# Cross attention with 8-wide heads: the leftover query rows get one key stack of 99 rows

## The chip, the cores and the metric

The kernel runs on one core of a Trainium2 chip. The metric is the device time of one execution in microseconds (us). TensorE (PE) multiplies matrices out of SBUF into PSUM, ScalarE (ACT), VectorE (DVE) and GpSimd (POOL) work element by element, and SyncE (SP) here issues nearly all DMA transfers. The engines run side by side and are ordered by semaphores alone.

## The reference

Four transformer blocks in a row work on x of shape (8, 100, 128): 8 batches of 100 queries, 128 features. All attend to the same context of shape (8, 1444, 96). Blocks 0, 2 and 3 have a cross attention with 16 heads that are 8 features wide, block 1 one with 64-wide heads. The 8-wide one computes, for each batch:

```python
q = (x @ w_q + b_q).reshape(B, T, H, HD).transpose(0, 2, 1, 3)      # T = 100, H = 16, HD = 8
k = (enc @ k_w + k_b).reshape(B, S, H, HD).transpose(0, 2, 1, 3)    # S = 1444
v = (enc @ v_w + v_b).reshape(B, S, H, HD).transpose(0, 2, 1, 3)
attn = softmax(einsum('bhtd,bhsd->bhts', q, k) * HD ** -0.5)        # block 3: masked by enc_mask first
ca = einsum('bhts,bhsd->bhtd', attn, v)
x = x + ca @ out_w + out_b
```

Everything is float32.

## The kernel before

**Stages.** The three 8-wide cross attentions are stages n = 0, 1, 2 of the same code, called by `pipeline(eng, step, n)` on every engine. A stage has steps i = -1 to 8. In step i the kernel prepares batch i+1 (keys, values, queries), finds the row maxima of batch i, and computes the weights and output of batch i-1. All steps are written out, and each engine runs its instructions in the order of the program. Step -1 only prepares batch 0 and starts its maxima; step 0 does not have an output yet; step 8 has only the output.

**Stacks.** Keys and queries are split in a high and a low part so that float32r matmuls keep the accuracy. `kh` and `kl` [128, 1444] hold all 16 heads' keys of a batch, 8 rows for each head. The 16 heads are four groups g of four heads. For each group a key stack `Kcat[p][:, g, :]` has 128 rows: 32 of kh, 32 of kh again, 32 of kl, then rows of ones (96 and 97 meet the row maximum of the queries, 98 the mask). `Qbd[p][:, g, :]` has the queries of that group, 4 heads x 100 = 400 columns, made block-diagonal by `mask4`. Both have three buffers.

**Units.** The first pass computes scores only for their row maxima: the 1,600 query rows of a batch are cut in tiles of 128, and the 1,444 keys in three parts of 482, 482 and 480, so a batch has 39 units. Units 0 to 35 are one matmul each: three full tiles of 128 of the 400 columns of a group. Each group leaves 16 columns, the last 16 queries of its last head. They are put together to a tile of 64 rows, units 36 to 38. Since the four groups have different key stacks, such a unit takes four matmuls that add up in PSUM, with the other groups' columns of `Qleft` zero (line 480). VectorE reduces each unit to a maximum (line 670).

**The order in a step.** Step i has 39 slots s. Slots 0 to 29 hold units 9 to 38 of batch i, slots 30 to 38 units 0 to 8 of batch i+1. In between lie the second pass (48 score matmuls of line 569 with 48 exponentials of ScalarE, line 635), the products with the values (line 612), four key projections at slots 3, 7, 11, 15 and three value projections at 19, 23, 27. At slot 33 the row maxima are turned; VectorE splits them (`nmTh8`, `nmTl8`), and SP loads them into rows 96 and 97 of Qbd (line 727, "mrow"). TensorE waits for that load (`mrow_loaded8`) before it begins step i+1:

```python
            if out:
                wait(pe, "mrow_loaded8", go, 32)
            for s in range(UNITS):
```

**SP's queue.** In a step SP issues, in this order: twelve transfers of 32 rows x 1444 columns from kh and kl into Kcat (line 719), as soon as the keys are there; the next context load into `ctxT8` (line 703) when the value projections are through; the two mrow transfers when VectorE has split the maxima. ScalarE may overwrite `kh` with the first key of the next step only when the transfers out of it have landed (`act_key`).

**POOL** builds Qleft and the four Qbd of the next batch (lines 684, 689), and in stage 2 issues the transfer of the mask row into Kcat (line 697). The first unit of a batch in stage 2 waits for it (`mask_loaded`).

**Queries.** `qr_pe`, `qr_act` and `qr_dve` make the queries of all batches before step -1, each of four groups in its three parts, in `QR` [128, 4, 800]. The outputs go to `O8`, which is another name for `YS` [128, 4, 800]; y, xc and sq of the layer norm lie in YS too.

## Time and profile before

| | |
|---|---|
| median of 3 runs | 2246.67 us (2244.6 to 2251.06) |
| the profiled execution, its own time | 2248.16 us |
| its span, first to last instruction | 2246.3 us |
| mean granted TensorE clock | 0.97 of full speed |
| instructions | 38773 |

The span is what the views of the trace show; 1.9 us lie around it. Matmuls are pipelined: the duration of one is longer than the distance to the next, so a matmul's cost is read from the start of one to the start of the next.

### The profile page before, as it was taken

What the parts mean: (1) busy time and instruction counts of PE and PEld (TensorE: products, weight loads), DVE (VectorE), ACT (ScalarE), POOL (GpSimd) and SP (SyncE); (2) the same over time, 40 slices, a digit from 0 to 9 for tenths busy, and PEclk for the clock granted to TensorE, in tenths of its full rate; (3) what the DMA queues carried; (4) which work ended last, traced back from release to release, by engine and by line L of the source; (5) the groups of instructions that cost most, each with busy time, mean ns of one, the idle gap of its engine ahead of it and who ended that gap; (6) DMA issues with size and microseconds to landing.
All of it is one profiled execution on the core that took longest, in us unless ns stands there. A gap on an engine that the chain in (4) does not pass through costs nothing.

```text
span 2246.3 us, 38773 instructions
## 1 busy us (share of the span) xinstructions
PE 2114.3 (94%) x15128; PEld 1495.6 (67%) x15128; DVE 1309.0 (58%) x2373; ACT 1191.6 (53%) x3220; POOL 384.4 (17%) x300
## 2 busy tenths in 40 slices
PE   6999999899899999999999988999999988999998
PEld 4666665555677777777765666666656666666665
DVE  5676761252577777777752656766723556666651
ACT  1456565471566666666642624565650631655654
POOL 5000100031221212121101650101000652001000
PEclk9999999999999999999999988999999998999999
DMA  3424211101000000000001024233100004242210
GB/s 91 92 51 91 61 41 39 52 1 31 21 22 12 11 22 22 12 21 1 1 1 49 1 60 98 53 70 81 41 2 32 1 21 91 51 100 53 64 28 8
DMA packets 21076, 89.92 MB, mean 40 GB/s; under 512 B 5882, under 2 KB 6686, under 8 KB 20510
## 3 DMA queue, kind: packets, MB, share of 16 engines
q1 hardware_dynamic: 20638, 87.25, 15.9%
q8 instruction: 121, 1.98, 0.4%
q14 instruction: 61, 0.50, 0.1%
q0 software_dynamic: 256, 0.19, 0.0%
HBM read 33.33 MB, written 0.41 MB: 15 GB/s over the span
## 4 chain that ended last, share of the span: by engine, by line
PE 76%; DVE 10%; ACT 6%; DMA 3%; issue 2%; SPq 1%; POOL 1%; ACTq 0%; DVEq 0%; POOLq 0%
PE PS L569 10%; PE PS L304 9%; PE PS L1045 9%; PE PS L1063 9%; PE PS L612 9%; PE PS L1030 6%; PE PS L477 5%; DVE mx L670 4%; ACT PT L635 3%; PE PS L328 3%; PE PS L508 3%; PE PS L489 3%; PE PS L480 2%; PE PS L755 2%; PE PS L775 1%
## 5 line engine op out<-in xcount | busy, mean ns | idle before, releaser
L670 DVE TENSOR_REDUCE mx<-PS 128x1 f32<-128x482 f32 (+1 forms) x936 | 562.4, 648 | 266.5 <-PE PS L477 170.4
L635 ACT ACTIVATE PT<-PS 128x400 f32<-128x400 f32 (+1 forms) x1152 | 503.5, 517 | 332.4 <-PE PS L569 331.9
L569 PE MATMUL PS<-Qbd,Kcat 128*128 128x400 f32 (+1 forms) x1152 | 403.4, 390 | 20.3 <-ACT PT L635 17.0
L477 PE MATMUL PS<-Kcat,Qbd 128*128 128x482 f32 (+1 forms) x864 | 368.2, 443 | 18.3 <-DMA Kcat<-kl 9.1
L569 PEld LDWEIGHTS PS<-Qbd,Kcat 128*128 128x128 f32 (+1 forms) x1152 | 213.5, 187 | 159.0 <-ACT PT L635 111.5
L1118 DVE TENSOR_REDUCE mx<-PS 128x1 f32<-128x482 f32 (+3 forms) x312 | 205.3, 658 | 151.6 <-PE PS L1045 150.9
L1086 ACT ACTIVATE P<-PS,shift 128x482 f32<-128x482 f32 (+1 forms) x288 | 189.4, 658 | 75.6 <-DVE shift L1122 75.6
L612 PE MATMUL PS<-PT,Vaug 128*32 128x200 f32 (+1 forms) x4608 | 227.8, 338 | 0.0
L1093 ACT ACTIVATE Ph<-PS 128x512 fp32r<-128x512 f32 (+4 forms) x312 | 178.9, 576 | 86.2 <-PE PS L1030 85.9
L1127 DVE TENSOR_TENSOR Pl<-PS,Ph 128x512 fp32r<-128x512 f32 (+4 forms) x312 | 205.3, 660 | 10.2 <-ACT Ph L1093 9.4
L477 PEld LDWEIGHTS PS<-Kcat,Qbd 128*128 128x128 f32 x864 | 164.5, 195 | 64.5 <-issue 24.9
L1063 PE MATMUL PS<-Ph,nhl 128*96 128x512 f32 (+1 forms) x576 | 182.6, 398 | 2.8 <-DVE Pl L1127 2.3
L612 PEld LDWEIGHTS PS<-PT,Vaug 128*32 128x32 f32 (+1 forms) x4608 | 135.4, 110 | 71.0 <-ACT PT L635 25.5
L1030 PE MATMUL PS<-const,P 128*128 128x128 f32 (+1 forms) x1152 | 173.0, 272 | 0.0
L1030 PEld LDWEIGHTS PS<-const,P 128*128 128x128 f32 (+1 forms) x1152 | 139.8, 137 | 43.4
L328 PEld LDWEIGHTS PS<-const 128*128 128x128 f32 x852 | 121.6, 206 | 54.5 <-DVE mx L670 18.6
L328 PE MATMUL PS<-const 128*128 128x112 f32 x852 | 136.5, 298 | 17.2 <-DVE BIG L840 4.0
L1045 PE MATMUL PS<-ch,Qh 96*128 96x482 f32 (+3 forms) x312 | 144.2, 462 | 4.2 <-ACT P L1086 4.2
L852 ACT ACTIVATE Pe<-PS,smx 100x100 f32<-100x100 f32 x384 | 125.9, 390 | 23.4 <-DVE srec L834 22.8
L684 POOL TENSOR_TENSOR Qleft<-QR,const 128x64 fp32r<-128x64 f32 x24 | 7.0, 291 | 682.3 <-PE PS L569 647.1
L1045 PE MATMUL PS<-ch,Ql 96*128 96x482 f32 (+3 forms) x312 | 118.5, 380 | 0.0
L1045 PE MATMUL PS<-cl,Qh 96*128 96x482 f32 (+3 forms) x312 | 118.5, 380 | 0.0
(155 smaller groups left out, 2921.4 us busy)
## 6 DMA issues: line engine op xcount, KB each, us to landing
Kcat<-kh SPq DMA_DIRECT2D x192, 180.5 KB, 3.8
Kcat<-kl SPq DMA_DIRECT2D x96, 180.5 KB, 5.1
ctxT<-in_ctxT SPq DMA_DIRECT2D x24, 541.5 KB, 4.2
raw<-in_ctxN SPq DMA_DIRECT2D x8, 576.0 KB, 3.6
raw<-in_ctxT SPq DMA_DIRECT2D x8, 541.5 KB, 4.2
WF<-in_wf SPq DMA_DIRECT2D x1, 4096.0 KB, 12.3
W<-in_w SPq DMA_DIRECT2D x1, 2688.0 KB, 9.0
W<-in_w SPq DMA_DIRECT2D x1, 1664.0 KB, 7.9
```

The source lines that it names most:

```text
L304: ins = pe.matmul(dst, lhsT, part, start=(i == 0), stop=(i == len(terms) - 1))
L328: pe.matmul(PS[:, bank, 0:112], ident, const[:, 0:112], start=True, stop=True, skip_group_check=True)
L477: last = pe.matmul(out, Qbd[r][:, t // 3, q0:q0 + 128], Kcat[r][:, t // 3, part], start=True, stop=True)
L569: pe.matmul(PS[0:TC[c], 4 + k % 3, 0:GQ], Kcat[po][:, g, TO[c]:TO[c] + TC[c]], Qbd[po][:, g, :], start=True, stop=True).then_inc(sem("st8" ...
L612: last = pe.matmul(PS[32 * j:32 * j + 32, 7, 2 * S * s:2 * S * (s + 1)], Vaug[po][0:TC[c], VW * c + 17 * pr:VW * c + 17 * pr + 32], pt_of( ...
L635: act.activation(pt_of(c)[0:TC[c], GQ * g:GQ * (g + 1)], PS[0:TC[c], 4 + k % 3, 0:GQ], ACT.Exp, scale=S8).then_inc(sem("exp8"), 1)
L670: dve.tensor_reduce(mx8[0:rows, u // 3, u % 3:u % 3 + 1], PS[0:rows, u % 3, 0:MC[u % 3]], AX.X, ALU.max).then_inc(sem("max_read8"), 1)
L1030: last = pe.transpose(PS[0:TC[c], 4 + u % 2, at + 128 * j:at + 128 * j + r], p1_of(bb, 4 * g + j)[0:r, TO[c]:TO[c] + TC[c]], ident[0:r, 0:r])
L1045: last = pe.matmul(PS[0:rows1(i), bank1(b, s), 0:MC[s % 3]], ql[:, g % 2, q], cc[p][:, part1(s % 3)], start=(a == 0), stop=(a == 2))
L1063: last = pe.matmul(PS[0:C, 6 + g % 2, 0:width1(g)], n[bb % 2][0:TC[c], c, :], x_[0:TC[c], u % 2, at:at + width1(g)], start=(c == 0 and a = ...
L1118: dve.tensor_reduce(mx1[0:r, i, s % 3:s % 3 + 1], PS[0:r, bank1(b, s), 0:MC[s % 3]], AX.X, ALU.max)\
L1127: last = dve.tensor_tensor(Pl[0:rows, u % 2, lo:hi], PS[0:rows, 4 + u % 2, lo:hi], Ph[0:rows, u % 2, lo:hi].bitcast(F32), ALU.subtract)
```

## The change

The four heads of the leftover queries get a key stack of their own, `Kleft` [99 rows, 1444]: 8 rows of kh for each of the four heads, the same again, 8 rows of kl each, then the rows for the maximum and the mask. A leftover unit is then one matmul. `Kleft` has two buffers, and twelve small transfers (8 rows x 1444 columns) fill one in each step, on SP, between the transfers into Kcat and the context load. The leftover queries must stand in the same rows: thirteen transfers in step -1 of each stage gather them from QR into `qleft` [99, 8 batches, 16], in pieces of 16 columns, and POOL multiplies that by `mask4`. QR is no longer a buffer of its own: group g of the queries lies in `YS[:, (g + 1) % 4, :]`, where the outputs are written later, batch by batch. The context load of batch 1 moves ahead of the transfers into Kleft; those of later batches stand behind them. The mask goes to Kcat and to Kleft, with one semaphore that the first unit of a batch waits for.

```diff
-        QR = sb("QR", [128, 4, N], F32R, e8c)
-        Qleft = [sb(f"Qleft{p}", [128, 320], F32R, e8c) for p in range(3)]
+        Qleft = [sb(f"Qleft{p}", [128, 64], F32R, e8c) for p in range(3)]
+        Kleft = [sb(f"Kleft{p}", [128, T], F32R, e8c) for p in range(2)]
+        qleft = sb("qleft", [128, B, 16], F32, e8c)
...
-            ctx_loaded8=16, kcat_loaded=192, mrow_loaded8=32, mask_loaded=16,
+            ctx_loaded8=16, kcat_loaded=192, mrow_loaded8=32, mask_loaded=32, kleft_loaded=192,
...
+        def QR(g):
+            return YS[:, (g + 1) % 4, :]
...
 def pe_unit8(pe, n, u, g, r, first, second):
+            if u == 3 * QT - 3:
+                wait(pe, "qbd_built", g, 5)
+                wait(pe, "kleft_loaded", g, 192)
+                pe.wait_ge(sem("ones_left"), 2 * (n + 1))
             if u == 0:
-                wait(pe, "qbd_built", g, 5)
+                wait(pe, "qbd_built", g, 4)
...
-                for a in range(4):
-                    last = pe.matmul(out, Qleft[r][:, 64 * a:64 * a + 64], Kcat[r][:, a, part],
-                                     start=(a == 0), stop=(a == 3))
+                last = pe.matmul(out, Qleft[r][0:99, :], Kleft[(g - 1) % 2][0:99, part], start=True, stop=True)
...
 def act_key(act, gp, k, bank):
             wait(act, "kcat_loaded", gp, 0)
+            wait(act, "kleft_loaded", gp, 0)
...
 def pool_iter8(pool, n, i, r, prep, mxs, out):
-                pool.tensor_tensor(Qleft[pp][:, :].rearrange("p (g e) -> p g e", e=80)[:, :, 0:16],
-                                   QR[:, :, bass.ds((i + 1) * S + 84, 16)].bitcast(F32),
-                                   mask4[:, 3:4].unsqueeze(2).broadcast_to([128, 4, 16]), ALU.mult)\
-                    .then_inc(sem("qbd_built"), 1)
                 for g in range(4):
                     pool.tensor_tensor(Qbd[pp][:, g, :].rearrange("p (j q) -> p j q", j=4),
-                                       QR[:, g, cols(i + 1)].bitcast(F32).unsqueeze(1).broadcast_to([128, 4, S]),
+                                       QR(g)[:, cols(i + 1)].unsqueeze(1).broadcast_to([128, 4, S]),
                                        mask4.unsqueeze(2).broadcast_to([128, 4, S]), ALU.mult)\
                         .then_inc(sem("qbd_built"), 1)
+                if i == -1:
+                    pool.wait_ge(sem("qleft_in"), 16 * 13 * (n + 1))
+                    settle(pool)
+                pool.tensor_tensor(Qleft[pp][0:99, :].rearrange("p (g e) -> p g e", g=4),
+                                   qleft[0:99, i + 1, :].unsqueeze(1).broadcast_to([99, 4, 16]),
+                                   mask4[0:99, :].unsqueeze(2).broadcast_to([99, 4, 16]), ALU.mult)\
+                    .then_inc(sem("qbd_built"), 1)
                 if n == 2:
                     if not isinstance(i, int) or i >= 0:
-                        pool.wait_ge(sem("mask_loaded"), 16 * (i + 1))
+                        pool.wait_ge(sem("mask_loaded"), 32 * (i + 1))
+                        settle(pool)
+                    if i >= 1:
+                        wait(pool, "smax8", gp - 2, UNITS)
                         settle(pool)
                     pool.dma_start(Kcat[pp][98:99, :, :], cmask_d[bass.ds(i + 1, 1), :, :].bitcast(U8))\
                         .then_inc(sem("mask_loaded"), 16)
+                    pool.dma_start(Kleft[(i + 1) % 2][98:99, :], cmask_d[bass.ds(i + 1, 1), 0, :].bitcast(U8))\
+                        .then_inc(sem("mask_loaded"), 16)
...
 def sp_iter8(sp, n, i, r, prep, mxs, out):
...
-            if prep and i + 2 < B:
+            if i == -1:
+                sp_context(sp, n, 1)
+            if prep:
+                if i >= 1:
+                    wait(sp, "smax8", gp - 2, UNITS)
+                    settle(sp)
+                for part, src in enumerate((kh, kh, kl)):
+                    for g in range(4):
+                        row = 32 * part + 8 * g
+                        sp.dma_start(Kleft[(i + 1) % 2][row:row + 8, :].bitcast(F32), src[32 * g + 24:32 * g + 32, :].bitcast(F32))\
+                            .then_inc(sem("kleft_loaded"), 16)
+                if i == -1:
+                    sp.wait_ge(sem("qr_split"), 4 * (n + 1))
+                    settle(sp)
+                    for part in range(3):
+                        for g in range(4):
+                            row = 32 * part + 8 * g
+                            sp.dma_start(qleft[row:row + 8, :, :], left_of(QR(g)[32 * part + 24:32 * part + 32, :]))\
+                                .then_inc(sem("qleft_in"), 16)
+                    sp.dma_start(qleft[96:99, :, :], left_of(QR(0)[96:99, :])).then_inc(sem("qleft_in"), 16)
+            if i >= 0 and i + 2 < B:
                 sp_context(sp, n, i + 2)
...
 def ones_v(n):
                 for p in range(3):
                     pool.memset(Vaug[p][:, :], 1.0).then_inc(sem("ones_v"), 1)
-                    pool.memset(Qleft[p][:, :].bitcast(F32), 0.0).then_inc(sem("zero_q"), 1)
...
+                for p in range(2):
+                    pool.memset(Kleft[p][96:128, :].bitcast(F32), 1.0).then_inc(sem("ones_left"), 1)
+                    pool.wait_ge(sem("ones_left"), 2 * n + p + 1)
```

The lines of `sp_iter8` follow the twelve transfers into Kcat; `ones_v` is POOL's work at the start of a stage. `left_of(ap)` takes the last 16 of each 100 columns. In `qr_dve` the two instructions write `QR(g)` in place of `QR[:, g, :]`.

## Rows read from the trace of the kernel before

**Rows 1.** The page: busy time of each engine, share, instructions.
```profile
PE 2114.3 (94%) x15128; PEld 1495.6 (67%) x15128; DVE 1309.0 (58%) x2373; ACT 1191.6 (53%) x3220; POOL 384.4 (17%) x300
```
**Rows 2.** Windows: length, busy PE, PEld, DVE, ACT, POOL, granted clock, DMA, GB/s.
```profile
63.50:66.00 2.50, 0.25 (x1) 0.28 (x2) 0.96 (x3) 0.00 (x0) 0.00 (x0) 1.00 1.00 231
66.00:74.00 8.00, 6.78 (x25) 4.82 (x25) 6.71 (x12) 0.00 (x0) 0.00 (x0) 0.58 0.07 17
74.00:82.00 8.00, 7.92 (x53) 5.62 (x53) 4.56 (x8) 5.19 (x12) 0.00 (x0) 0.78 0.00 0
114.90:155.20 40.30, 39.40 (x371) 27.12 (x365) 27.21 (x50) 24.02 (x57) 3.54 (x5) 1.00 0.30 71
```
**Rows 3.** Line 480, the whole span: its matmuls, and who waited for them.
```profile
L480 PE MATMUL PS<-Kcat,Qleft x288: 372/379/470, 60.3 to 2179.8; 128*64 128x482 f32 x96, 128*64 128x480 f32 x48
...
  DVE mx L670: 95.6, 72
```
**Rows 4.** Timeline of SP in step 1: start, us, line, transfer, count.
```profile
91.09 5.41 SPq L719 DMA_DIRECT2D Kcat<-kh  x8
96.61 2.44 SPq L719 DMA_DIRECT2D Kcat<-kl  x4
102.92 0.33 SPq L703 DMA_DIRECT2D ctxT<-in_ctxT  x1
112.27 0.63 SPq L727 DMA_DIRECT2D Qbd<-nmTh  x1
112.95 0.60 SPq L727 DMA_DIRECT2D Qbd<-nmTl  x1
```
**Rows 5.** Timeline of TensorE: Kcat awaited in step 0, heads of steps 1, 2, 3.
```profile
65.75 0.45 PE L477 MATMUL PS<-Kcat,Qbd 128*128 128x482 f32 x1 [2.39 <-DMA Kcat<-kl]
...
72.89 0.77 PE L477 MATMUL PS<-Kcat,Qbd 128*128 128x482 f32 x1 [0.47 <-DMA Qbd<-nmTl]
...
114.92 0.19 PEld L477 LDWEIGHTS PS<-Kcat,Qbd 128*128 128x128 f32 x1 [0.15 <-DMA Qbd<-nmTl]
...
155.21 0.48 PE L477 MATMUL PS<-Kcat,Qbd 128*128 128x482 f32 x1
```
**Rows 6.** Timeline of TensorE in step 2: leftover units, then a plain one.
```profile
144.05 1.02 PE L480 MATMUL PS<-Kcat,Qleft 128*64 128x482 f32 x4
144.91 0.34 PE L569 MATMUL PS<-Qbd,Kcat 128*82 128x400 f32 x1
...
146.93 1.04 PE L480 MATMUL PS<-Kcat,Qleft 128*64 128x480 f32 x4
147.80 0.34 PE L569 MATMUL PS<-Qbd,Kcat 128*82 128x400 f32 x1
147.98 0.38 PE L477 MATMUL PS<-Kcat,Qbd 128*128 128x482 f32 x1
148.19 0.52 PE L569 MATMUL PS<-Qbd,Kcat 128*82 128x400 f32 x2
```
**Rows 7.** Timeline at the head of stage 2: SP, POOL, TensorE.
```profile
1857.56 0.58 SPq L703 DMA_DIRECT2D ctxT<-in_ctxT  x1
...
1858.93 0.29 POOL L684 TENSOR_TENSOR Qleft<-QR,const 128x64 fp32r<-128x64 f32 x1 [11.96 <-DVE QR L428]
...
1862.41 0.67 POOL L697 DMA_DIRECT2D Kcat<-in_cmask  x1
...
1865.86 0.58 PE L477 MATMUL PS<-Kcat,Qbd 128*128 128x482 f32 x1 [2.04 <-POOL Qbd L689]
```
**Rows 8.** DMA queues, 91.8 to 102 us (Kcat of step 1): packets, MB, share.
```profile
DMA packets 550, 2.16 MB, mean 212 GB/s; under 512 B 176, under 2 KB 176, under 8 KB 550
...
q1 hardware_dynamic: 550, 2.16, 99.1%
```
**Rows 9.** The page: a DMA issue over 128 rows, KB, us to landing.
```profile
WF<-in_wf SPq DMA_DIRECT2D x1, 4096.0 KB, 12.3
```
**Rows 10.** DMA queues, 70 to 74 us (the two mrow transfers of step 0).
```profile
DMA packets 16, 0.01 MB, mean 3 GB/s; under 512 B 8, under 2 KB 16, under 8 KB 16
```
**Rows 11.** DMA queues, 102.9 to 107.5 us (one context load).
```profile
q1 hardware_dynamic: 112, 0.55, 41.4%
```
**Rows 12.** DMA busy tenths, 29 to 38 us in 40 slices of 0.225 us.
```profile
DMA  9998999797999797699178999960000000000000
```
**Rows 13.** Timeline of ScalarE in step 0: the first key of batch 1.
```profile
44.63 0.47 ACT L495 ACTIVATE kh<-PS 128x361 fp32r<-128x361 f32 x1 [11.96 <-PE PS L489]
```

More of the change, by code:

```diff
@@ L201, in build @@
         OWNER = dict(
-            sync="ctx_loaded8 kcat_loaded mrow_loaded8 ctx_loaded1 cn_loaded",
+            sync="ctx_loaded8 kcat_loaded kleft_loaded mrow_loaded8 ctx_loaded1 cn_loaded",
             tensor="kproj vproj smax8 nmT8 st8 pv8 sums8 bcast8 scored1 turned1 pv1 bcast1 self_scores self_turned self_pv",
@@ L424, in qr_dve @@
                 gone(dve, f"qr{n}_{g}")
-                dve.tensor_copy(QR[:, g, :], qf[g % 2]).then_inc(sem("qr_high"), 1)
+                dve.tensor_copy(QR(g).bitcast(F32R), qf[g % 2]).then_inc(sem("qr_high"), 1)
                 dve.wait_ge(sem("qr_high"), 4 * n + g + 1)
-                dve.scalar_tensor_tensor(QR[:, g, :], QR[:, g, :].bitcast(F32), bcol("negsel"), qf[g % 2],
+                dve.scalar_tensor_tensor(QR(g).bitcast(F32R), QR(g), bcol("negsel"), qf[g % 2],
                                          ALU.mult, ALU.add).then_inc(sem("qr_split"), 1)
@@ L698, in pool_iter8, with left_of @@
                         .then_inc(sem("mask_loaded"), 16)
+                    pool.dma_start(Kleft[(i + 1) % 2][98:99, :], cmask_d[bass.ds(i + 1, 1), 0, :].bitcast(U8))\
+                        .then_inc(sem("mask_loaded"), 16)
+        def left_of(ap):
+            return ap.rearrange("p (b q) -> p b q", q=S)[:, :, 84:S]
         def sp_context(sp, n, b):
@@ L1476, in ones_v @@
                     pool.memset(Vaug[p][:, :], 1.0).then_inc(sem("ones_v"), 1)
-                    pool.memset(Qleft[p][:, :].bitcast(F32), 0.0).then_inc(sem("zero_q"), 1)
-                pool.wait_ge(sem("zero_q"), 3 * (n + 1))
+                pool.wait_ge(sem("ones_v"), 3 * (n + 1))
                 for p in range(3):
@@ L1485, in _ @@
             pool.wait_ge(sem("const_in"), 16)
-            pool.wait_ge(sem("zero_q"), 3)
             pool.wait_ge(sem("qr_split"), 4)
@@ L1498, in _ @@
             ones_v(1)
-            pool.wait_ge(sem("zero_q"), 6)
             pool.wait_ge(sem("qr_split"), 8)
@@ L1507, in _ @@
             ones_v(2)
-            pool.wait_ge(sem("zero_q"), 9)
             pool.wait_ge(sem("qr_split"), 12)
```

## The prediction

> **What bounds the kernel now.** The program has three 8-wide stages, here 0, 1 and 2; each runs steps i = -1 to 8. I first read the engine totals [rows 1]: TensorE counts as busy for 94% of the span, the next engine for 58%. A share of the whole span proves nothing for one stage, so I read one steady step by windows [rows 2]: in 40.3 us TensorE is busy 39.4, VectorE 27.2 and ScalarE 24.0, at full clock. TensorE sets the pace of steps 1 to 7. The row of the touched line [rows 3] then shows who wants the work that goes: 288 matmuls, and VectorE waited 95.6 us for them, 72 times. So matmuls taken away there are worth their TensorE time, as long as no other wait ends later at the head of a step.
>
> The head of a step is the place to look. SP loads the row maxima into Qbd (the "mrow" transfers, line 727), and TensorE waits for both before anything else in the next step. In step 1 SP issued them at 112.27 and 112.95 [rows 4], and TensorE went on at 114.92 [rows 5], its weight load having idled 0.15 for exactly this. So mrow and TensorE arrive almost together now. Whatever makes mrow later costs in full.
>
> **What the change takes away.** A unit of leftover rows takes four matmuls: from 144.05 to 144.91 and from 146.93 to 147.80, 0.87 us to the next matmul, while a one-matmul unit takes 0.21 (147.98 to 148.19) [rows 6]. Contraction over 99 rows in place of 128 leaves the 482 columns as they are, so I give the new unit 0.21. Three units save 3 x 0.66 = 1.98 us in a step. In step 0 they save nothing: there TensorE waits for Kcat before the first unit of the next batch (65.75, idle 2.39, released by Kcat<-kl) [rows 5], and this load ends when it did. Left are steps 1 to 7 of three stages: 21 x 1.98 = 41.6 us.
>
> **What it adds at no cost.** Two memsets of Kleft (a quarter of Kcat's columns) take the place of three of Qleft, and POOL idles for 11.96 us after its memsets until the queries come [rows 7]. Qleft's product has the size it had and moves behind Qbd; it would matter only if unit 36 came within a microsecond of it, and that unit is a whole step away. The queries that share YS are written by the same two VectorE instructions. The second mask transfer of a step is one more POOL issue, a step ahead of use. Kleft itself is not needed until unit 36 of the next step. The first unit waits for four products of POOL in place of five, worth 0.3 us at most.
>
> **What it adds on SP's queue.** Twelve transfers of 8 rows x 5776 B stand behind the twelve of Kcat, and in front of the next context load and of mrow. This is where I expect the gain to go, so I work it out for step 1.
>
> SP issues Kcat<-kl until 96.61 + 2.44 = 99.05 [rows 4]. The queue is then still full: in 91.8 to 102 its transfers keep the 16 DMA engines 99.1% busy and move 2.16 MB, 212 GB/s [rows 8], which is 0.87 us for each 180.5 KB transfer of 32 rows. Twelve take 10.5 us; begun some 0.9 after the first issue at 91.09, they drain at about 102.5. TensorE, after the saving, is ready for step 2 at 114.92 - 1.98 = 112.9.
>
> How long does a Kleft transfer take? No row shows 8 long rows. By the issues, the lower end is 0.61 (four took 2.44) [rows 4]. If a DMA engine is what limits the rows, each takes what a Kcat packet took: 99.1% of 16 engines over 10.2 us is 162 us, and 550 - 176 = 374 data packets make 0.43 each [rows 8]; on eight engines, one transfer per 0.43, hidden under the issue of 0.61. If the SBUF rows are what limits, a quarter of the rows has a quarter of the rate, and 46 KB takes as long as 180.5 KB did: 0.87. Two rows help to choose. The load of WF over 128 rows lands 4096 KB in 12.3 us, latency included, so at least 340 GB/s [rows 9]: four times the rows have well over Kcat's rate, with the same sixteen engines. And the two mrow transfers, of four source rows each, leave 16 packets, 8 of them under 512 B [rows 10]: four data packets and four small ones per transfer, where Kcat has 32 and 16, so a transfer of few rows uses few engines. Kcat's rate goes with its rows, so I take 0.87.
>
> The Trainium skill has a rule that speaks against this change. Its page "SBUF — State Buffer", section "Door 1: The DMA port swizzle", gives SBUF 16 DMA ports of about 27.2 GB/s, each serving groups of four neighbouring partitions; 32 neighbours reach eight ports and 8 reach two. An estimate from it is 46.2 KB at 54 GB/s, 0.85 us for each transfer, and Kcat's 212 GB/s [rows 8] agrees with eight ports. By this page the sum below would be some 5 us smaller; by the reading of 0.43 it would be the first rival's.
>
> Twelve at 0.87 are 10.5 us, from 102.5 to 113.0. The context load follows: its packets took 41.4% of 16 engines over 4.6 us [rows 11], 1.9 us on each. On the engines that Kleft kept busy it ends at 114.9. mrow comes last in the same queue. Its normal tail from second issue to TensorE is 1.97 (112.95 to 114.92); behind a full queue only packets and landing are left, 0.2 to 1.6, and I take 1.2: 116.1. So TensorE waits 116.1 - 112.9 = 3.2 us, more than it saved.
>
> **The sum.**
> - Steps 1 to 5 (with context load), 15 in all: +3.2 - 1.98 = +1.2 each, 18 us.
> - Step 6 (Kleft, no context load): mrow at 114.2, a wait of 1.3: three times -0.7, -2 us.
> - Step 7 (no load): three times -1.98, -6 us.
> - Step 0: Kcat lands at 65.75 with the queue empty of it some 0.4 earlier; 65.3 + 10.5 + 1.9 + 1.2 = 78.9 against 72.89 [rows 5]: 6 us, three times, 18 us.
> - First key of step 0: ScalarE may overwrite kh only when Kleft has landed. The queue is busy until 35.2 [rows 12], Kleft then until 45.7, landed at 46.1; ScalarE starts at 44.63 now [rows 13]. The next key's matmul waits for this one, and the units queue behind it: 1.5 us, in stages 0 and 1, 3 us. In later steps the keys come after mrow, and so after Kleft.
> - Head of stage 2: POOL may issue the first mask transfers only after Qleft, which waits for the 13 small query transfers, and the first unit waits for both masks. SP ends its context issue at 1858.14 [rows 7]; 12 + 13 issues at 0.65 (0.61 to 0.68, [rows 4]) end at 1874.4, landed 1.3 later; Qleft 0.3; one POOL issue of 0.67 and then the second transfer, at most 3.45 to land (issued at 1862.41, the first unit at 1865.86) [rows 7]: 1880.1 against 1865.86, +14 us. Bounds: 6 if an issue costs the 0.33 of a context load [rows 4], 20 if the 64 B pieces are slow.
> - The clock. After the idle 63.5 to 66 the granted clock falls from 1.00 to a mean of 0.58 and 0.78 in the next two windows, 2.4 to 1.2 GHz for some ten us [rows 2]. Step 1 began inside that and took 72.89 to 114.92, 42.0 us; step 2, without it, 40.3 [rows 5]. That is 1.7 us for some 4.4 us at 1.2 GHz, 0.4 per us. A new idle stretch of 3.2 us at the head of 15 more steps should bring the clock down again; with a third of those ten us each time, 3.5, it costs 1.4, 21 us. Bounds 0 (it stays up) and 45.
>
> In all 18 - 2 - 6 + 18 + 3 + 14 + 21 = +66 us. The profiled execution took 2248.2 us and the median of the runs is 2246.7, 1.5 less: about 2312 us.
>
> **The rivals.** *Kleft is hidden, and the kernel is faster.* If each Kleft transfer takes no longer than its issue, they end at 99.05 + 12 x 0.61 + 1.3 = 107.7, the context by 110, and mrow is on time. For it: TensorE is the bound [rows 2], SP has 13 us free here [rows 4], and successive Kleft transfers touch different SBUF rows, so they may overlap. Against: the two rates above. Then -41.6 + 14 = -28: 2219 us, 2211 if the issues are short.
>
> *Kleft is late by as much as it saves.* At 0.70 us per transfer the waits at the heads of steps 0 to 6 and stage 2 take back the 41.6: this is the point from which the first rival decides. Between 0.66 and 0.74 the time is within 0.5% of now, about 2246.
>
> *The clock stays up.* mrow is late as forecast, but 3 us of idle time a step do not lower the clock: 2312 - 21 = 2291. For it: before, the idle stretch stood beside slow units. I count this with the forecast.
>
> *mrow does not wait.* By the Trainium skill ("DMA: Bandwidth & Descriptors", section "Why a DMA increments its semaphore by 16 and not by 1") a transfer of eight rows runs on the eight lowest-numbered engines and one of four rows on the four lowest. [rows 10] agree with the count of four; no row names the engines. If mrow rode on others, only the context load and the waits of stage 2 would be late, which is near the first rival.
>
> **How the numbers follow.** Forecast with or without the clock: 0.70, its own range 2270 to 2365 (0.80 us per transfer and no clock cost, to 0.92 with 3 us of clock cost a step). Hidden or on other engines: 0.20. Even: 0.10, half of it within 0.3% (about what a measurement of this kernel can tell from no change, 6.7 us), the rest split. To leave out no more than two in ten, the range reaches into the fast case: 2228 to 2365. Faster 0.22, same 0.05, slower 0.73.
>
> **What would show it.** Right: TensorE idle for about 3 us before the first matmul of each step, released by Qbd<-nmTl; mrow issued on time but landing some 5 us later; granted clock under 1.00 at the heads of steady steps; the leftover units at 0.21 us; stage 2's first unit 14 us later than stage 1's, counted from the queries. Wrong: no idle time there, and steps of 38.3 us. What would break it most is a Kleft transfer well under 0.70 us.

## The result, and the profile after

The changed kernel takes 2227.15 us (median of five runs, 2220.17 to 2230.58) against 2246.67 us before: ratio 0.9912, 95% interval 0.9891 to 0.9934, so it is 0.9% faster. The forecast of 2312 us was wrong in its sign, and the time lies just under the range. What happened is the first rival, "Kleft is hidden". The profiled execution took 2230.58 us, its span is 2228.7 us and its mean granted clock 0.959.

In the changed file the units stand at line 486, the leftover unit at 488, the second pass at 577, Kcat's transfers at 739, Kleft's at 750, the query transfers at 758, the context load at 723 and mrow at 767.

The page's engine totals, and windows of the stretch around step 0's wait and of steady step 2 (length, busy time of PE, PEld, DVE, ACT, POOL, granted clock, DMA share, GB/s):

```profile
PE 2079.6 (93%) x14912; PEld 1474.9 (66%) x14912; DVE 1304.0 (59%) x2373; ACT 1188.6 (53%) x3220; POOL 394.7 (18%) x305
```

```profile
60.00:66.00 6.00, 2.90 (x11) 1.95 (x12) 2.31 (x6) 0.00 (x0) 0.00 (x0) 0.61 0.66 128
...
111.30:149.60 38.30, 37.42 (x364) 25.88 (x356) 27.06 (x50) 23.87 (x57) 3.54 (x5) 1.00 0.40 89
```

A steady step lasts 38.3 us where it lasted 40.3 [rows 2]: the whole 1.98 us came, at full clock. The timeline of TensorE shows where: leftover units in step 2, and the heads of the steps.

```profile
63.10 0.74 PE L486 MATMUL PS<-Kcat,Qbd 128*128 128x482 f32 x1 [4.27 <-DMA Kcat<-kl]
...
71.96 0.77 PE L486 MATMUL PS<-Kcat,Qbd 128*128 128x482 f32 x1 [1.56 <-DMA Qbd<-nmTl]
...
111.37 0.51 PE L486 MATMUL PS<-Kcat,Qbd 128*128 128x482 f32 x1
...
139.84 0.38 PE L488 MATMUL PS<-Kleft,Qleft 99*64 99x482 f32 x1
140.06 0.35 PE L577 MATMUL PS<-Qbd,Kcat 128*82 128x400 f32 x1
```

A leftover unit now takes 0.22 us (139.84 to 140.06) where it took 0.87 [rows 6], and the head of step 2 has no idle time. SP's timeline of step 1 answers to [rows 4]:

```profile
89.44 5.41 SPq L739 DMA_DIRECT2D Kcat<-kh  x8
94.97 2.44 SPq L739 DMA_DIRECT2D Kcat<-kl  x4
97.52 5.38 SPq L750 DMA_DIRECT2D Kleft<-kh  x8
102.94 2.63 SPq L750 DMA_DIRECT2D Kleft<-kl  x4
105.61 0.44 SPq L723 DMA_DIRECT2D ctxT<-in_ctxT  x1
108.72 0.62 SPq L767 DMA_DIRECT2D Qbd<-nmTh  x1
109.38 0.59 SPq L767 DMA_DIRECT2D Qbd<-nmTl  x1
```

After the context issue SP is free for 2.7 us (106.05 to 108.72). mrow then goes out, and TensorE follows 1.99 us after the second issue, as before (1.97). mrow's tail is as short as it was, so no backlog stands in front of it, and Kleft must have been quicker than 0.87 us a transfer. The DMA view of 140.5 to 143.5 us, where only Kleft is under way:

```profile
DMA packets 90, 0.25 MB, mean 85 GB/s; under 512 B 46, under 2 KB 46, under 8 KB 90
...
q1 hardware_dynamic: 90, 0.25, 44.7%
```

90 - 46 = 44 data packets took 44.7% of 16 engines over 3 us, 21.5 us: 0.49 us each. 44 packets of eight-row transfers are 5.5 transfers in 3 us, 0.55 us each.

The head of stage 2, on POOL and TensorE, answers to [rows 7]:

```profile
1834.16 3.28 POOL L693 TENSOR_TENSOR Qbd<-YS,const 128x400 fp32r<-128x400 f32 x4 [11.24 <-DVE YS L433]
1851.60 0.29 POOL L700 TENSOR_TENSOR Qleft<-qleft,const 99x64 fp32r<-99x64 f32 x1 [14.15 <-DMA qleft<-YS]
1852.11 0.69 POOL L711 DMA_DIRECT2D Kcat<-in_cmask  x1 [0.22 <-issue]
```

```profile
1855.04 0.74 PE L486 MATMUL PS<-Kcat,Qbd 128*128 128x482 f32 x1 [17.60 <-POOL Qbd L693]
```

TensorE starts 20.9 us after POOL's first work of the stage (1834.16) where it started 6.9 after it [rows 7]: 14.0 us lost, 14 forecast.

The account of the two profiled executions (-17.6 us in span):

| part | before | after | difference |
|---|---|---|---|
| steps 1 to 7 (from the second mrow issue of step 0 to that of step 7), stages 0, 1, 2 | 275.9, 277.7, 282.1 | 262.2, 264.7, 268.9 | -39.8 |
| head of stage 2 (from POOL's first work to TensorE's first unit) | 6.9 | 20.9 | +14.0 |
| from the last mrow issue to the end | 62.2 | 66.9 | +4.7 |
| all else | | | +3.5 |

The third row is no work of the change: the same instructions ran in it, the last 31 us of them at a granted clock of 1.00 before (2215 to 2246.3 us) and of 0.83 and 0.84 after (2197.7 to 2228.7 us). In the other kernels run below this stretch took from 62.3 to 67.0 us, whatever was changed. It may be a part of why executions of one kernel differ by 10 us; only one execution of each kernel has a trace, so this is not shown. The row "all else" is nearly all step 0, which from the first unit of batch 0 to the second mrow issue is 1.2, 0.3 and 1.7 us longer in the three stages. Since the spans differ by such chance, the sizes below are taken from medians, and from the step lengths.

### The profile page after: what moved, and what is told of

Same layout as the page of the kernel before. It is cut to its first block, busy times and chain, and to the rows that moved or that the text cites. A ratio compares the mean times of both kernels' runs of the same rounds, so it can differ in the third digit from the quotient of the medians.

```text
span 2228.7 us, 38752 instructions
## 1 busy us (share of the span) xinstructions
PE 2079.6 (93%) x14912; PEld 1474.9 (66%) x14912; DVE 1304.0 (59%) x2373; ACT 1188.6 (53%) x3220; POOL 394.7 (18%) x305
## 4 chain that ended last, share of the span: by engine, by line
PE 76%; DVE 9%; ACT 6%; DMA 3%; issue 3%; SPq 2%; POOL 1%; ACTq 0%; DVEq 0%; POOLq 0%
PE PS L577 10%; PE PS L305 10%; PE PS L1085 9%; PE PS L1103 9%; PE PS L620 9%; PE PS L1070 6%; PE PS L486 5%; DVE mx L678 4%; PE PS L329 3%; ACT PT L643 3%; PE PS L516 3%; PE PS L496 3%; PE PS L795 2%; PE PS L815 1%; DMA Qbd<-nmTl 1%
## 5 line engine op out<-in xcount | busy, mean ns | idle before, releaser
L693 POOL TENSOR_TENSOR Qbd<-YS,const 128x400 fp32r<-128x400 f32 x96 | 78.9, 852 | 595.5 <-PE PS L577 567.8
L329 PEld LDWEIGHTS PS<-const 128*128 128x128 f32 x852 | 125.0, 211 | 54.3 <-DVE mx L678 18.3
```

Source lines behind the costliest of these rows:

```text
L329: pe.matmul(PS[:, bank, 0:112], ident, const[:, 0:112], start=True, stop=True, skip_group_check=True)
```

## The experiments

"Change" is the changed kernel; a ratio is to the kernel before on the same chip. The medians of the kernel before beside these runs were 2249.56 to 2250.44 us, where it had 2246.67 beside the change, so the third column is uncertain by some 3 us, and the ratio is the better measure.

| kernel | median us | against the change | ratio, 95% interval |
|---|---|---|---|
| four matmuls | 2265.74 | +38.6 | 1.0073, 1.0047 to 1.0099 |
| masks first | 2213.93 | -13.2 | 0.9851, 0.9826 to 0.9876 |
| twelve more transfers | 2379.07 | +151.9 | 1.0578, 1.0547 to 1.0609 |
| five more transfers | 2284.76 | +57.6 | 1.0161, 1.0137 to 1.0186 |
| by group | 2251.09 | +23.9 | 1.0010, 0.9995 to 1.0025 |
| same rows | 2271.92 | +44.8 | 1.0109, 1.0083 to 1.0135 |
| early keys | 2226.71 | -0.4 | 0.9906, 0.9881 to 0.9930 |
| mrow between | 2224.89 | -2.3 | 0.9891, 0.9867 to 0.9915 |
| all three | 2214.10 | -13.1 | 0.9848, 0.9825 to 0.9871 |

**Four matmuls: is the gain TensorE's?**

```diff
-                last = pe.matmul(out, Qleft[r][0:99, :], Kleft[(g - 1) % 2][0:99, part], start=True, stop=True)
+                for a in range(4):
+                    last = pe.matmul(out, Qleft[r][0:99, :], Kleft[(g - 1) % 2][0:99, part], start=True, stop=True)
```

> The changed kernel, but a leftover unit does its one matmul on Kleft four times into the same place (start and stop each time), so it takes TensorE as long as a unit took before; every transfer of the change stays. The output is the same. Theory A (TensorE sets the pace of steps 1 to 7 and the Kleft transfers lie under other work): the 21 x 1.98 = 41.6 us come back in full, 2227 + 42 = 2269 us, steady steps of 40.3 us, no longer idle time at the heads of steps than before. Theory B (mrow is already late in the changed kernel and part of the matmul time hides behind it): less than 1 us per step comes back, 2240 to 2250 us. By theory A the rest of the change costs 2269 - 2247 = 22 us, of which 13.9 were seen at the head of stage 2.

38.6 us come back in the median, and 42.0 in steps 1 to 7 of the profile (276.7, 278.3 and 282.7 us). Theory A holds: TensorE sets these steps, and what the change adds costs them next to nothing (837.8 us in the 21 steps, 835.6 before).

**Masks first: the head of stage 2.** The two `dma_start` of the masks of step -1 move ahead of this wait:

```diff
+                if n == 2 and i == -1:
+                    pool.dma_start(Kcat[pp][98:99, :, :], cmask_d[bass.ds(i + 1, 1), :, :].bitcast(U8))\
+                        .then_inc(sem("mask_loaded"), 16)
+                    pool.dma_start(Kleft[(i + 1) % 2][98:99, :], cmask_d[bass.ds(i + 1, 1), 0, :].bitcast(U8))\
+                        .then_inc(sem("mask_loaded"), 16)
                 if i == -1:
                     pool.wait_ge(sem("qleft_in"), 16 * 13 * (n + 1))
```

> The changed kernel, but in step -1 of stage 2 POOL issues the two mask transfers ahead of its wait for the thirteen query transfers, in place of behind it; the output is the same. Theory A (the first unit of stage 2 waits only for the masks, and those only for their place behind Qleft): the 13.9 us come back, 2227 - 14 = 2213 us, and the first unit comes some 7 us after the queries. Theory B (the time is given back at the next wait: the first key of step 0 waits for the Kleft transfers, or unit 36 for Qleft): under 5 us gained, 2222 us or more. Theory C (the long idle also holds the clock down behind it): more than 14 comes back, up to 18, 2209 us.

13.2 us come back. TensorE's first unit, in its timeline:

```profile
1839.25 0.74 PE L486 MATMUL PS<-Kcat,Qbd 128*128 128x482 f32 x1 [5.18 <-DMA Kleft<-in_cmask]
```

POOL began at 1830.78 there, so the unit comes 8.5 us later, in place of 20.9. Theory A holds. Qleft itself is ready only at 1848.5 and delays nobody. No other kernel here is faster than this one beyond the noise.

**More Kleft transfers: how near is the edge?** In steps 1 to 6 each Kleft transfer is followed by one that copies 1024 of its columns to a tile that nobody reads; in the second kernel only for the first five (`if i >= 1 and row < 40`).

```diff
+                        if i >= 1:
+                            sp.dma_start(Kdup[row:row + 8, :].bitcast(F32), src[32 * g + 24:32 * g + 32, 0:1024].bitcast(F32))\
+                                .then_inc(sem("dup_in"), 16)
```

> The changed kernel, but in steps 1 to 6 of each stage each transfer into Kleft is followed by one more of the same 8 source rows and 1024 of their 1444 columns into a tile that nobody reads (12 more transfers per step, waited for by ScalarE's first key of the next step); the output is the same. In the changed kernel SP has 2.7 us free between the context issue and the mrow transfers of step 1. Theory A (SP's issue of 0.66 us sets the rate of these transfers): 12 x 0.66 = 7.9 us more on SP, so mrow is 5.2 us late, TensorE waits that long at the heads of steps 2 to 6, and 4.8 us at that of step 7 (no context load): 15 x 5.2 + 3 x 4.8 = 92 us, 2319 us. Theory B (a transfer of 8 rows takes 0.87 us, as predicted, and only the changed kernel's spare time hid it): 10.5 us more, mrow 7.8 us late, 137 us, 2364 us. On the clock: by the step of the prediction that idle time at a step's head lowers it, 0.4 us for each us of low clock comes on top, some 20 to 40 us; if the idle time alone does not lower it, nothing, and the granted clock of the steps stays at 1.00.

> As the kernel with twelve more transfers per step in steps 1 to 6, but with only five more (the first four of kh's first copy and the first of its second), so that the idle time at the heads of the steps is near the 3.2 us of the prediction; the output is the same. SP gets 5 x 0.66 = 3.3 us more, 0.6 us beyond the 2.7 it has free; with twelve more, mrow also took 1.5 us longer from issue to TensorE, since the context load went right ahead of it: about 2.1 us of new idle time in each of 18 steps. Theory A (idle time of this length does not lower the clock): 18 x 2.1 = 38 us, 2265 us, granted clock 1.00 all through the steady steps. Theory B (it does, at the prediction's 1.4 us for a step): 63 us, 2290 us, and the granted clock is under 0.9 behind the heads of steps. Theory C (the spare time of SP hides nearly all of it): 18 x 0.6 = 11 us, 2238 us.

With twelve more, TensorE's timeline at the head of step 2, and windows around it:

```profile
120.92 0.77 PE L487 MATMUL PS<-Kcat,Qbd 128*128 128x482 f32 x1 [7.73 <-DMA Qbd<-nmTl]
```

```profile
105.00:112.00 7.00, 7.00 (x69) 4.25 (x61) 5.98 (x12) 3.06 (x7) 3.54 (x5) 1.00 0.40 58
...
115.00:120.00 5.00, 0.00 (x0) 0.00 (x0) 0.00 (x0) 0.00 (x0) 0.00 (x0) 0.51 0.62 144
120.00:125.00 5.00, 4.08 (x11) 3.49 (x11) 1.98 (x3) 2.30 (x5) 0.00 (x0) 0.50 0.00 1
125.00:130.00 5.00, 4.90 (x46) 3.18 (x45) 2.89 (x5) 2.94 (x7) 0.00 (x0) 0.97 0.01 3
```

With five more, the heads of steps 2 and 3 and windows behind the first:

```profile
113.53 0.77 PE L487 MATMUL PS<-Kcat,Qbd 128*128 128x482 f32 x1 [2.15 <-DMA Qbd<-nmTl]
...
156.22 0.77 PE L487 MATMUL PS<-Kcat,Qbd 128*128 128x482 f32 x1 [3.32 <-DMA Qbd<-nmTl]
```

```profile
112.00:114.00 2.00, 0.47 (x1) 0.47 (x2) 0.01 (x1) 0.00 (x0) 0.00 (x0) 0.76 0.10 21
114.00:118.00 4.00, 4.00 (x15) 3.49 (x15) 2.44 (x4) 2.58 (x6) 0.00 (x0) 0.70 0.01 4
118.00:122.00 4.00, 3.91 (x42) 2.40 (x41) 2.43 (x5) 2.67 (x7) 0.00 (x0) 1.00 0.00 0
```

This is what the prediction described: mrow behind a full queue, TensorE idle at each head, and a lower granted clock there. With twelve more it was 1.00 (2.4 GHz) while TensorE worked, and 0.51 and 0.50 (1.2 GHz) in the windows in which TensorE stood still and began again.

How long TensorE waited for mrow in all (us, times) stands in the view of mrow's source line, for the change and for five more:

```profile
  PE PS L486: 7.4, 9
...
  PE PS L487: 47.1, 19
```

With five more the waits grow by 39.7 us of the 57.6. The other 18, put down to the clock, are 0.45 us for each us of idle time (the prediction had 1.4 for 3.2, 0.44). Theory B of that run holds. With twelve more the wait is 130.6 us, 123.2 above that of the change and so between theory A (92, the issues alone) and theory B (137): mrow now goes out right behind the context load, and TensorE follows 3.53 us after its second issue, in place of 1.99. The other 28.7 of the 151.9 us are 0.23 for each us.

In step 1 with five more, mrow's second issue comes 0.74 us later than in the change (110.12 against 109.38), and TensorE follows 3.41 us after it. So of the new idle time about a third is SP's issue and two thirds are the backlog in front of mrow. Each added transfer reads the rows of the one before it, so these two runs do not tell number from rows; the next ones do. 3.3 us more of SP's issues in a step (5 x 0.66) turn a gain of 0.9% into a loss of 1.6%.

**The transfers alone.** Behind the end of the kernel, in groups of 24 that are waited for; the cut is the edit of the second of the three runs. Neighbouring transfers write different rows (`row`), so only their source rows are the same or not.

```diff
+                for j in range(24):
+                    g = (j % 4, 0, j // 3 % 4, j % 4)[test]
...
+                        row = 8 * (j % 12)
+                        eng.dma_start(Kleft[j // 12][row:row + 8, :].bitcast(F32), kh[32 * g + 24:32 * g + 32, :].bitcast(F32))\
```

> The changed kernel with transfers added behind its end, when nothing else runs, to time them alone; what the kernel computes is not touched. SP and ScalarE each issue twelve at the same time and wait until all 24 have landed. Test 1: 24 transfers of 8 rows x 5776 B from kh to Kleft, their source rows going round the four groups. Test 2: the same, all from rows 24 to 31. Test 3: 24 of 32 rows, as into Kcat. Test 4: SP alone, twelve of 8 rows from the same rows. Theory A (a DMA engine takes 0.43 to 0.49 us for a packet of 5776 B, and eight rows run on eight engines at once): tests 1 and 2 take 24 x 0.46 = 11 us and the landing of one, test 3 24 x 0.87 = 21 us, test 4 is set by SP's issues, 12 x 0.66 = 8 us. Theory B (the rate goes with the rows, as predicted): tests 1 and 2 take 24 x 0.87 = 21 us, as long as test 3, and test 4 takes 10.5. Theory C (the rate goes with the rows of one group, but different groups overlap): test 1 takes 11, test 2 takes 21, test 4 takes 10.5.

Test 1 ran at 67 GB/s, test 2 at 50, test 3 at 211, and test 4, SP alone from the same rows, at 51. In test 1 SP and ScalarE needed 1.1 us for each issue (9 in 9.92 us), but both read the same group at the same time, so theory C can't be read from it. The test was repeated with one queue.

> As the transfers timed alone, but SP alone issues, 24 transfers per test, and waits until all have landed. Test 1: 8 rows, the source going round the four groups from one transfer to the next, as the change does. Test 2: all from rows 24 to 31. Test 3: three in a row from the same rows, then the next group. Test 4: 32 rows, as into Kcat. With two queues, transfers from the same rows came to 50 GB/s, 0.87 us of a DMA engine per packet, while in the steady steps of the changed kernel it was 0.49. Theory C (transfers in a row from the same source rows limit each other, those from different groups don't): test 1 is set by SP's issue, 24 x 0.66 = 16 us, test 2 takes 24 x 0.87 = 21 us, test 3 lies between, 18 to 20 us, test 4 takes 21 us. Theory D (it was the two queues that limited each other): tests 1, 2 and 3 all take 16 us.

The DMA view of the middle of tests 1, 2 and 3:

```profile
DMA packets 335, 0.97 MB, mean 69 GB/s; under 512 B 168, under 2 KB 168, under 8 KB 335
q1 hardware_dynamic: 335, 0.97, 41.7%
...
DMA packets 243, 0.70 MB, mean 50 GB/s; under 512 B 122, under 2 KB 122, under 8 KB 243
q1 hardware_dynamic: 243, 0.70, 48.5%
...
DMA packets 260, 0.76 MB, mean 63 GB/s; under 512 B 129, under 2 KB 129, under 8 KB 260
```

Test 2: 48.5% of 16 engines over 14 us, 108.6 us on 121 data packets, 0.90 us each. The tests took 18.3, 23.8, 21.0 and 23.6 us with the last landing. Test 1 keeps SP's pace, and the times are some 1 to 3 us above those of theory C. Theory C holds in the order of the tests and in the rates: the price that was forecast is that of transfers from the same rows.

> As the transfers timed alone on SP's queue, 24 of 8 rows per test, with other orders of their source rows. Test 1: rows 24 to 31 and 56 to 63 in turn (groups 0 and 1). Test 2: rows 24 to 31 and 88 to 95 in turn (groups 0 and 2). Test 3: groups 0, 1, 2, 3 in turn, as the change does. Test 4: groups 0, 2, 1, 3 in turn. Before, all from the same rows gave 50 GB/s and a spacing of 0.87 us, and the four groups in turn 69 GB/s at SP's own pace of 0.66 us. Theory E (rows 32 apart use the same ports of SBUF; the Trainium skill states this on its page SBUF - State Buffer, section Door 1: The DMA port swizzle): test 1 is as slow as one group alone, 50 GB/s, test 2 as fast as SP issues, 69 GB/s, tests 3 and 4 as well. Theory F (only the very same rows limit each other): all four at 69 GB/s.

Windows in tests 1 (groups 0 and 1) and 2 (groups 0 and 2); the last column is GB/s:

```profile
2225.00:2230.00 5.00, 0.00 (x0) 0.00 (x0) 0.00 (x0) 0.00 (x0) 0.00 (x0) 0.50 0.51 52
2230.00:2235.00 5.00, 0.00 (x0) 0.00 (x0) 0.00 (x0) 0.00 (x0) 0.00 (x0) 0.50 0.47 50
...
2250.00:2255.00 5.00, 0.00 (x0) 0.00 (x0) 0.00 (x0) 0.00 (x0) 0.00 (x0) 0.50 0.45 67
2255.00:2260.00 5.00, 0.00 (x0) 0.00 (x0) 0.00 (x0) 0.00 (x0) 0.00 (x0) 0.50 0.49 72
```

Theory E holds: rows 24 to 31 and 56 to 63 limit each other as if they were the same rows, rows 24 to 31 and 88 to 95 do not. Tests 3 and 4 ran at 66 to 73 GB/s in their full windows, at SP's pace. Whether the order 0, 2, 1, 3 would drain a backlog faster than 0, 1, 2, 3 was not tried.

**The same twelve transfers in another order, and from the same rows.** Does this decide the time of the kernel?

```diff
-                for part, src in enumerate((kh, kh, kl)):
-                    for g in range(4):
+                for g in range(4):
+                    for part, src in enumerate((kh, kh, kl)):
```

> The changed kernel, but the two loops over the twelve Kleft transfers are exchanged: group by group, the three transfers from the same rows (kh, kh, kl) one behind the other, in place of part by part round the four groups; transfers, bytes and output are the same. Theory C (transfers in a row from the same rows take 0.87 us each, those that go round the groups 0.5): the twelve take 8 to 10.5 us on the DMA engines in place of 6, mrow and the context load come up to 2.5 us later, most of the spare 2.7 us goes, and the steps have up to 1.5 us of idle time at their heads: 2230 to 2265 us. Theory D (the order does not matter): 2227 us, within 0.3%.

```diff
-                        sp.dma_start(Kleft[(i + 1) % 2][row:row + 8, :].bitcast(F32), src[32 * g + 24:32 * g + 32, :].bitcast(F32))\
+                        sp.dma_start(Kleft[(i + 1) % 2][row:row + 8, :].bitcast(F32), src[24:32, :].bitcast(F32))\
```

> The changed kernel, but all twelve Kleft transfers of every step read the same rows, 24 to 31 (of kh or kl), so that the leftover units of three groups of heads multiply with another group's keys and the output differs; number, size and issues of the transfers are the same. Theory C: each takes the 0.87 us that the prediction gave it, SP's issue goes up to 0.78 as in the transfers timed alone, and the prediction's sum comes out: mrow some 3 us late at the heads of the steps, clock below 1.00 behind them, 2280 to 2330 us (forecast: 2312). Theory D (the order does not matter): 2227 us, within 0.3%.

With two loops exchanged the whole gain is gone (ratio 1.0010). Since groups 0 and 1 limit each other like the same rows, the new order even puts six such transfers in a row. It also brings writes to rows 32 apart together (0 and 32, for instance), which no run separates from the reads. With all twelve from the same source rows, and the targets of the change, the kernel is 1.1% slower than before: there the source rows alone decide. Windows of that kernel around the head of step 2, SP's second mrow issue, and the head:

```profile
105.00:114.00 9.00, 9.00 (x97) 5.43 (x95) 7.33 (x15) 4.49 (x11) 3.54 (x5) 1.00 0.60 92
114.00:118.00 4.00, 2.23 (x36) 1.83 (x36) 2.11 (x5) 0.02 (x1) 0.00 (x0) 0.80 0.17 57
118.00:122.00 4.00, 4.00 (x16) 3.28 (x15) 2.28 (x5) 3.24 (x8) 0.00 (x0) 0.77 0.00 0
```

```profile
113.00 0.58 SPq L767 DMA_DIRECT2D Qbd<-nmTl  x1
...
116.78 0.77 PE L486 MATMUL PS<-Kcat,Qbd 128*128 128x482 f32 x1 [1.72 <-DMA Qbd<-nmTl]
```

SP was free before mrow (its context issue ended at 111.49, mrow began at 112.34), so mrow was issued on time, but TensorE followed 3.78 us after the second issue in place of 1.99: the case of the prediction. TensorE waits for mrow 39.1 us in all (19 times) in place of 7.4, and 26.7 us (17 times) by group. Theory C holds in both as a mechanism. The second kernel's median, 2271.92, lies below the 2280 to 2330 that were expected: a wait is 2.1 us on average, where 3.2 had been forecast.

What a us of idle time costs in clock is known only roughly, and only if all of the longer time that is not this wait is put down to the clock. By medians it is 0.45 with five more, 0.23 with twelve, 0.24 by group and 0.41 with the same rows; by the lengths of steps 1 to 7 in the profiled executions it is 0.56, 0.26, 0.61 and 0.44.

**Step 0.** The key projections of step 0 earlier, then mrow between Kleft's transfers of kh and kl in step 0, then both with the masks first.

```diff
+        def kp(i):
+            return [3, 5, 7, 9] if i == 0 else KP
...
+                    if part == 2 and i == 0:
+                        sp_mrow(sp, gm, pm)
```

> The changed kernel, but in step 0 of each stage the four key projections of batch 1 stand at slots 3, 5, 7, 9 in place of 3, 7, 11, 15 (on TensorE, ScalarE and VectorE); the output is the same. Theory A (step 0 ends with a wait for Kcat, and Kcat follows the last key): the last key comes 6 slots of 0.57 us = 3.4 us earlier, the wait of 4.27 us before the first unit of batch 1 goes down to about 1, and three stages gain 10 us: 2217 us. Theory B (each key needs some 2 us through ScalarE and VectorE, so that two slots are too few and TensorE stands still between the keys): gain under 1 us per stage, 2224 to 2230 us. Theory C (the shorter wait also keeps the clock up in the first units of batch 1): 2 us more per stage, 2211 us.

> The kernel with the early keys in step 0 (slots 3, 5, 7, 9), and in step 0 SP issues the two mrow transfers between the eight Kleft transfers of kh and the four of kl, in place of behind the context load; the output is the same. With early keys alone Kcat's wait went from 4.27 to 1.00 us, but VectorE had split the maxima at 66.31, SP issued mrow only at 67.36 and 68.03, behind the context load, and TensorE went on at 71.40. Theory A (in step 0 mrow waits behind Kleft and the context load, the case that was predicted for every step): mrow goes at 66.4 and 67.1, TensorE goes on at about 69.0, 2.4 us earlier in three stages, and the clock falls less: 2217 to 2220 us. Theory B (the landing is held up by the transfers already in the queue, not by the order behind it): under 1 us per stage, 2225 us or more. Theory C (kh comes free later, and the first key of step 1 waits for the four late Kleft transfers): the gain is given back in step 1, 2225 to 2230 us.

> The changed kernel with the masks of step -1 in stage 2 ahead of the wait for the query transfers, the early keys in step 0, and mrow between the Kleft transfers in step 0; the output is the same. Theory A (the three places are independent): the 13.3 us of the masks and the 8 us of step 0 add up, 2205 us. Theory B (step 0 of stage 2 is set by another transfer, so that stage 2 gains nothing more): 2208 to 2210 us. Theory C (as with the early keys alone, the time of step 0 moves to another wait): 2214 us, as with the masks alone.

None gains what was hoped for. The heads of TensorE's timeline with early keys, and with mrow between as well:

```profile
62.31 0.46 PE L490 MATMUL PS<-Kcat,Qbd 128*128 128x482 f32 x1 [1.00 <-DMA Kcat<-kl]
...
71.40 0.77 PE L490 MATMUL PS<-Kcat,Qbd 128*128 128x482 f32 x1 [3.41 <-DMA Qbd<-nmTl]
```

```profile
64.16 0.46 PE L490 MATMUL PS<-Kcat,Qbd 128*128 128x482 f32 x1 [0.78 <-DMA Kcat<-kl]
...
71.35 0.77 PE L490 MATMUL PS<-Kcat,Qbd 128*128 128x482 f32 x1 [1.32 <-DMA Qbd<-nmTl]
77.40 1.54 PE L500 MATMUL PS<-ctxT,W 97*128 97x361 f32 x2 [2.81 <-DMA ctxT<-in_ctxT]
```

Kcat's wait of 4.27 us goes down to 1.00, and the wait for mrow rises from 1.56 to 3.41: its second issue comes 1.5 us earlier (68.03 against 69.50), but TensorE goes on only 0.56 earlier (71.40 against 71.96), so the transfers in front of it hold it up. With mrow ahead, the context load comes last, and step 1 waits 2.81 us for it. So in step 0 it is SP's queue that is full, and each new order tried here only chose which transfer is late. All three together give 2214.10, as the masks alone do.

## Why the prediction was wrong, step by step

**The step that failed** is the price of a Kleft transfer: "Kcat's rate goes with its rows, so I take 0.87". The figure is right for transfers that follow each other from the same rows (0.87 to 0.90 us, 50 GB/s), and the step that took it as the price of twelve in a row, one behind the other, is wrong: these go round the four groups, overlap, and drain in 0.55 us each, 0.49 us a packet, faster than SP issues them (0.66). Twelve end about when their issue does, and SP has 2.7 us free before mrow. The working had the other reading beside it (0.43 a packet on eight engines, hidden under the issue) and set it aside because Kcat's rate goes with its rows. The runs show that this holds for transfers that share rows, and not for neighbours in the queue that read others. The first rival named this ("successive Kleft transfers touch different SBUF rows, so they may overlap") and was given 0.20, together with the fourth. Its own sum, 2219 us, left out the longer step 0.

The estimate of 0.85 us from the Trainium skill went the same way. By the Trainium skill, page "SBUF — State Buffer", section "Door 1: The DMA port swizzle", rows 32 apart lie on the same port and rows 64 apart on another. The runs agree, with 50 to 52 GB/s for groups 0 and 1 in turn and 67 to 72 for groups 0 and 2. The prediction took from this page the rate of one transfer and left out its map, by which groups 0 and 1 share two ports and groups 2 and 3 two others; no run here tests groups 2 and 3 as a pair.

**mrow late costs in full, and the idle time costs clock.** Right as mechanisms, and not reached by this kernel: five more transfers bring both, and so do twelve from the same rows. The clock's price of 0.44 per us lies within the 0.23 to 0.61 measured. The 1.2 us that the sum gave mrow's tail behind a full queue stood on no row, and no run isolates it.

**The TensorE saving.** Right: 1.98 us a step forecast, 39.8 us in 21 steps measured, 41.6 forecast.

**Step 0 saves nothing.** Right: from the first unit of batch 0 to that of batch 1 28.2 us before (37.52 to 65.75) and 28.3 after (34.79 to 63.10). Its cost of 6 us by a late mrow was 1.8, 0.8 and 1.7 us in the three stages, from the first unit of batch 0 to the head of step 1. In stage 0 the wait for mrow there is 1.56 us in place of 0.47; the granted clock fell in both kernels (0.61 from 60 to 66 us, and 0.58 from 66 to 74 before [rows 2]). The first key's delay, forecast at 1.5 us, was 0.4 (7.55 us after the first unit in place of 7.11).

**Head of stage 2.** Right: 14.0 us, and 13.2 come back when the masks go first.

**Edits at no cost.** Right for steps 1 to 7, by the four matmuls. In stage 2 the first unit of batch 1 waits 6.05 us in place of 3.40. Most of this is the time saved before it, as in stage 0, where the wait grew from 2.39 to 4.27. Whether the rest, 0.8 us, comes from the masks of batch 2, which POOL now issues at 1881.11 amid Kcat's transfers, was not tried.

**What would break it.** The prediction had named "a Kleft transfer well under 0.70 us" and steps of 38.3 us as the signs, and these are what the profile shows.

## What to carry to other kernels

The price of a small transfer out of SBUF depends on the transfers next to it: ask which rows two neighbours in the queue read, and let them alternate between rows that do not limit each other; here the order of two loops is worth 22 to 24 us. A queue with an urgent short transfer at its end has an edge: measure how much room is left (2.7 us here), since beyond it each microsecond of waiting cost itself and a quarter to six tenths of a microsecond more, put down to the clock. And where a new transfer must finish before a stage can begin, look at what was merely put behind its wait: here two masks moved ahead of it brought 13 us.

## What was not expected of the hardware

- Rows 24 to 31 and 56 to 63, read in turn, give 50 to 52 GB/s, as little as one of them alone; rows 24 to 31 and 88 to 95 give 67 to 72 at SP's own pace.
- SP and ScalarE, issuing at the same time, needed 1.1 us for each issue, where SP alone needed 0.66. Both read the same rows at a time there, so whether the second engine or the rows did it is open.
- When TensorE had stood idle for 2.15 and 1.72 us at the head of a step, the windows with this idle time and behind it showed mean granted clocks of 0.70 to 0.80, after 1.00 while TensorE worked (from 104 to 111 us with five more transfers, from 105 to 114 with the same rows).
